# First norm's turn by permuted identity products, its high parts on ScalarE, and the positions of heads 8 to 11 taken off in four pieces

## What was changed

The turn of the first norm is made by matrix products against columns of the identity picked in window order, in two pieces a tile, so PSUM already holds window order. ScalarE writes the high part of part a straight from PSUM; VectorE makes the unrounded value and the low part, image by image. The products of queries and keys go by image pair: both tiles' first pair, then both second pairs. GpSimd forms the low part of the queries' second pair and issues the key moves of heads 0 and 1 ahead of its zeroing of the values' buffer. The positions of heads 8 to 11 are made and taken off PSUM on a new schedule (`REL_STEPS`): one direction and one half at a time, high and low parts in separate steps, with the two PSUM banks exchanged and `relb` 1 after `pv` 0. The block of zeros leaves the `misc` input, and `misc` is loaded ahead of the second part of the weights. Also cut from the diff below is the helper `token_parts`, which is no longer called.

```diff
@@ -88,6 +88,9 @@
 V_FIRST, V_BEFORE = 5, (2, 3, 5)
 BLOCKS_BY_IMAGE = 4
 LEAD = 2 * UNITS
+REL_STEPS = {(0, 0): [("relb", 0)], (1, 5): [("relb", 1)],
+             (0, 4): [("place_hi", 0, 0)], (1, 0): [("place_lo", 0, 0)], (1, 1): [("place_hi", 0, 1)], (1, 4): [("place_lo", 0, 1)],
+             (2, 1): [("place_hi", 1, 0)], (2, 3): [("place_lo", 1, 0)], (2, 4): [("place_hi", 1, 1)], (3, 0): [("place_lo", 1, 1)]}
 RING = 6
 
 COL_LN1, COL_LN2, COL_QK, COL_V, COL_FC1 = 0, 4, 8, 8 + NT, 10 + NT
@@ -115,10 +118,10 @@
         keys[ROW_MASK[n - 1], T:] = np.where(real[n], MASKED, 0)
         queries[n - 1] = win == n
     keys[ROW_MAX] = 1.0
-    misc = np.zeros((128, 128 + GRID + HB), np.float32)
+    misc = np.zeros((128, 128 + HB), np.float32)
 
     misc[:, :128] = np.eye(128)
-    misc[np.arange(128), 128 + GRID + np.arange(128) % HB] = HD ** 0.5
+    misc[np.arange(128), 128 + np.arange(128) % HB] = HD ** 0.5
     return keys, queries, misc
@@ -199,7 +202,7 @@
             uses[b] += 1
             turn[key] = (b, uses[b])
 
-        first = [("norm1", 0), ("norm1", 1), ("norm1", 2), ("norm1", 3), ("qk", 0, 0), ("qk", 0, 1), ("qk", 1, 0), ("qk", 1, 1)]
+        first = [("norm1", 0), ("norm1", 1), ("norm1", 2), ("norm1", 3), ("qk", 0, 0), ("qk", 1, 0), ("qk", 0, 1), ("qk", 1, 1)]
         first += [("rel", d, e) for e in range(2) for d in range(2)] + [("qk", 2, 0), ("qk", 2, 1)]
         first_banks = itertools.cycle(range(8))
         for key in first:
@@ -224,25 +227,20 @@
                     for k, s in zip(V_BEFORE, values[V_FIRST:]):
                         steps.insert(steps.index(("max", 0, k) if k < UNITS else ("maxrow", 0, 0)), s)
                     steps.insert(steps.index(("maxrow", 0, 0)) + 1, ("warm", 0, 0))
-                if n == 0 and u == 0:
-                    steps.append(("relb", 0))
                 steps.append(("score", n, u))
-                if n == 0 and u == 4:
-                    steps.append(("relb", 1))
                 if n and u == PV_AT:
                     steps += [("pv", n - 1, k) for k in range(PV_PARTS)]
+                steps += REL_STEPS.get((n, u), [])
                 if n == NH - 2 and u < 2 * (NT - 1):
                     steps.append(("turn", u // 2, u % 2))
-        for e in range(2):
-            steps.insert(steps.index(("maxrow", e + 1, 0)) + 1, ("place", e))
         steps += [("pv", NH - 1, u) for u in range(PV_PARTS)] + [("turn", NT - 1, k) for k in range(2)]
         kinds = {"v": "v", "max": "spare", "maxrow": "spare", "turn": "spare", "score": "score", "pv": "pv"}
         banks = {"v": (2, 3, 4), "spare": (0, 1, 7), "score": (2, 3, 4), "pv": (5, 6)}
         count = {k: 0 for k in banks}
         for s in steps:
             if s[0] == "relb":
-                take(s, banks["pv"][s[1]])
-            elif s[0] not in ("warm", "place") and (s[0] != "pv" or s[2] == 0):
+                take(s, banks["pv"][1 - s[1]])
+            elif s[0] not in ("warm", "place_hi", "place_lo") and (s[0] != "pv" or s[2] == 0):
                 k = kinds[s[0]]
                 take(s, banks[k][count[k] % len(banks[k])])
                 count[k] += 1
@@ -464,9 +458,9 @@
 
             load_x(0)
             load_x(2)
+            sp.dma_start(misc[:], c_misc).then_inc(misc_loaded, 16)
             for h in range(2):
                 sp.dma_start(w_ab[64 * h:64 * h + 64, 1], w_qkv[CA:C, :]).then_inc(qkv_loaded[1], 16)
-            sp.dma_start(misc[:], c_misc).then_inc(misc_loaded, 16)
             sp.dma_start(cols[:], vec_cols).then_inc(cols_loaded, 16)
             load_bias(sp, 0, 2)
             load_bias(sp, 1, 2)
@@ -525,6 +519,14 @@
             pool.wait_ge(tables_zeroed, 1)
             for j in range(HB):
                 nc.gpsimd.tensor_scalar_mul(rel_table[:, :, 0:OFFS, j], rel_raw[:], head_of_row[:, j:j + 1]).then_inc(rel_placed, 1)
+            pool.wait_ge(full_placed, 1)
+            read(pool, ("qk", 0, 1))
+            at = images(1)
+            for to, of, hi in zip(two_windows(qk_lo[:, 0, at]), two_images(q_full[:, 0, at]), two_windows(qk_hi[:, 0, at])):
+                last = nc.gpsimd.tensor_tensor(to, of, hi, ALU.subtract)
+            last.then_inc(qk_lo_done, 1)
+            move_k(pool, 0)
+            move_k(pool, 1)
             pool.wait_ge(tok_lo_b, B)
             nc.gpsimd.memset(shared[:, half_shared:v_end + NH * VD], 0.0).then_inc(v_zeroed, 1)
             pool.wait_ge(v_zeroed, 1)
@@ -533,14 +535,6 @@
             nc.gpsimd.memset(v_parts[0:HALF, :, 1, :, HD:VD], 1.0).then_inc(v_ones, 1)
             nc.gpsimd.memset(v_parts[0:STRIP, :, 2, :, HD:VD], 1.0).then_inc(v_ones, 1)
             nc.gpsimd.memset(v_pad[0:HALF, :, HD:VD], 1.0).then_inc(v_ones, 1)
-            pool.wait_ge(full_placed, 1)
-            read(pool, ("qk", 0, 1))
-            at = images(1)
-            for to, of, hi in zip(two_windows(qk_lo[:, 0, at]), two_images(q_full[:, 0, at]), two_windows(qk_hi[:, 0, at])):
-                last = nc.gpsimd.tensor_tensor(to, of, hi, ALU.subtract)
-            last.then_inc(qk_lo_done, 1)
-            move_k(pool, 0)
-            move_k(pool, 1)
             for d in range(2):
                 move_rel_lo(pool, 0, d)
                 move_rel_lo(pool, 1, d)
@@ -612,13 +606,16 @@
 
                 b = which + "b"
                 full = tok_full[which][:, c % (B if c < B else 2)]
+                if which == "norm1":
+                    ps = arrive(act, ("norm1a", c))
+                    nc.scalar.activation(tok[:, 0, tokens(c)], ps[:, 0:IMG], ACT.Identity, bias=cols[:, col + 1:col + 2],
+                                         scale=cols[:, col:col + 1]).then_inc(tok_hi_a, 1)
                 if c >= B + 2:
                     act.wait_ge(tok_lo_b, c - 1)
                 ps = arrive(act, (b, c % B))
                 bk, _ = turn[(b, c % B)]
-                for to, of in token_parts(full[0:CB, IMG:2 * IMG], ps[0:CB, 0:IMG], which):
-                    last = nc.scalar.activation(to, of, ACT.Identity, bias=cols[0:CB, col + 3:col + 4], scale=cols[0:CB, col + 2:col + 3])
-                last.then_inc(drained[bk], 1)
+                nc.scalar.activation(full[0:CB, IMG:2 * IMG], ps[0:CB, 0:IMG], ACT.Identity, bias=cols[0:CB, col + 3:col + 4],
+                                     scale=cols[0:CB, col + 2:col + 3]).then_inc(drained[bk], 1)
                 read(act, (b, c % B))
                 nc.scalar.copy(tok[0:CB, 2, tokens(c)], full[0:CB, IMG:2 * IMG]).then_inc(tok_hi_b, 1)
@@ -650,8 +647,9 @@
             for c in range(B):
                 token_hi(c, "norm1", COL_LN1)
             act.wait_ge(biases_placed, 96)
+            act.wait_ge(nothing_set, 1)
             for i in (1, 2):
-                nc.scalar.activation(qk_hi[:, i, T:], zeros, ACT.Identity, bias=qk_bias(i)).then_inc(pad_hi_done, 1)
+                nc.scalar.activation(qk_hi[:, i, T:], nothing[:, 0:GRID], ACT.Identity, bias=qk_bias(i)).then_inc(pad_hi_done, 1)
             for key in first:
                 if key[0] == "norm1":
                     continue
@@ -674,9 +672,9 @@
                         last = nc.scalar.copy(v[0:keys, 3 * c + m, :, 0:HD],
                                               ps[0:keys, (m % 2) * C:(m % 2 + 1) * C].rearrange("p (h d) -> p h d", d=HD))
                     last.then_inc(drained[b], 1)
-                elif s[0] == "place":
-                    for d in range(2):
-                        rel_hi_part(("relb", s[1]), rows_b(d), relb_hi[rows_b(d)], d, s[1], relb_hi_done)
+                elif s[0] == "place_hi":
+                    _, e, d = s
+                    rel_hi_part(("relb", e), rows_b(d), relb_hi[rows_b(d)], d, e, relb_hi_done)
                 elif s[0] == "maxrow":
                     n = s[1]
                     ps = arrive(act, s)
@@ -778,11 +776,13 @@
                 ps = arrive(dve, key)
                 if c >= B + 2:
                     dve.wait_ge(tok_lo_a, c - 1)
-                for to, of in token_parts(full[:, 0:IMG], ps[:, 0:IMG], which):
-                    last = nc.vector.tensor_scalar(to, of, cols[:, col:col + 1], cols[:, col + 1:col + 2], ALU.mult, ALU.add)
-                last.then_inc(drained[b], 1)
+                if which == "norm1":
+                    dve.wait_ge(tok_hi_a, c + 1)
+                nc.vector.tensor_scalar(full[:, 0:IMG], ps[:, 0:IMG], cols[:, col:col + 1], cols[:, col + 1:col + 2],
+                                        ALU.mult, ALU.add).then_inc(drained[b], 1)
                 read(dve, key)
-                nc.vector.tensor_copy(tok[:, 0, tokens(c)], full[:, 0:IMG]).then_inc(tok_hi_a, 1)
+                if which == "norm2":
+                    nc.vector.tensor_copy(tok[:, 0, tokens(c)], full[:, 0:IMG]).then_inc(tok_hi_a, 1)
 
             def token_lo(c, which):
                 full = tok_full[which][:, c % (B if c < B else 2)]
@@ -827,13 +827,12 @@
             normalise(nc.vector, 1, 0)
             normalise(nc.vector, 2, 0)
```

(47 more changed lines are left out.)

## What the kernel has to compute

```python
B, H, W, C = (4, 16, 16, 192)
NH, WS = (12, 14)
...
    qkv = (x.reshape(Bw, S, C) @ qkv_w + qkv_b).reshape(Bw, S, 3, NH, HD)
    ...
    attn = jnp.einsum('bqd,bkd->bqk', q * scale, k)
    ...
    rel_h = jnp.einsum('bhwc,hkc->bhwk', r_q, Rh)
    rel_w = jnp.einsum('bhwc,wkc->bhwk', r_q, Rw)
    attn = (attn.reshape(Bw * NH, WS, WS, WS, WS) + rel_h[:, :, :, :, None] + rel_w[:, :, :, None, :]).reshape(Bw * NH, S, S)
    attn = jax.nn.softmax(attn, axis=-1)
    out = (attn @ v).reshape(Bw, NH, WS, WS, HD).transpose(0, 2, 3, 1, 4)
...
shortcut = x
h = layer_norm(x, ln1_g, ln1_b)
win, Hp, Wp = window_partition(h)
win = attention(win, qkv_w, qkv_b, proj_w, proj_b, rel_pos_h, rel_pos_w)
h = window_unpartition(win, Hp, Wp)
x = shortcut + h
m = layer_norm(x, ln2_g, ln2_b)
m = jax.nn.gelu(m @ fc1_w + fc1_b, approximate=False) @ fc2_w + fc2_b
return x + m
```

## The kernel as it stood

| what | before |
|---|---|
| median of 3 runs | 152.4 us (152.24 to 155.1) |
| the profiled execution, its own time | 152.48 us |
| its span in the trace | 150.7 us |
| PE busy | 135.7 us (90%) |
| DVE busy | 91.7 us (61%) |
| ACT busy | 85.2 us (57%) |
| POOL busy | 60.0 us (40%) |
| mean granted TensorE clock | 0.966 |

### One profiled run, no edit

How to read it: one execution, slowest core, us unless ns; L and a number is a source line. 1 busy time by engine, 2 the same in 40 slices (tenths; PEclk the granted TensorE clock), 3 DMA queues, 4 the chain that set the end, 5 groups by cost and what they waited for, 6 DMA issues and landing times.

```text
span 150.7 us, 3852 instructions
## 1 busy us (share of the span) xinstructions
PE 135.7 (90%) x1471; PEld 110.4 (73%) x1473; DVE 91.7 (61%) x233; ACT 85.2 (57%) x203; POOL 60.0 (40%) x113
## 2 busy tenths in 40 slices
PE   6956499999798799999999999998998999999993
PEld 2433178898677678888888888775775899988992
DVE  0799945836565959776678676332478986810010
ACT  0499624987047184876679777678816283215300
POOL 8449681899995424255662700000005006000000
PEclk9999959999999659999999999999999999999999
DMA  5990999785499441456442000001400000030011
GB/s 153 288 173 1 225 210 205 193 224 169 137 255 257 132 141 62 123 169 204 145 154 85 1 5 3 5 0 18 145 0 0 4 0 0 0 104 4 0 52 52
DMA packets 9362, 15.45 MB, mean 103 GB/s; under 512 B 3152, under 2 KB 6464, under 8 KB 9344
## 3 DMA queue, kind: packets, MB, share of 16 engines
q0 software_dynamic: 2752, 7.91, 22.4%
q1 hardware_dynamic: 5488, 6.55, 15.4%
q10 hardware_dynamic: 1104, 0.74, 2.2%
HBM read 6.04 MB, written 0.79 MB: 45 GB/s over the span
## 4 chain that ended last, share of the span: by engine, by line
PE 68%; ACT 12%; DVE 11%; issue 3%; DMA 3%; ACTq 1%; SPq 0%; DVEq 0%
PE bank L949 18%; PE bank L1174 10%; PE bank L1077 6%; PE bank L1109 5%; PE bank L1045 5%; DVE nm L862 5%; PE bank L973 4%; PE bank L1050 3%; PE bank L1065 3%; DMA x_sb<-x 3%; ACT relb_hi L647 2%; PE bank L1116 2%; PE bank L1161 2%; PE bank L1158 2%; ACT shared L620 2%
## 5 line engine op out<-in xcount | busy, mean ns | idle before, releaser
L862 DVE TENSOR_REDUCE nm<-bank 98x2 fp32r<-98x392 f32 (+1 forms) x72 | 39.1, 597 | 15.1 <-PE bank L1051 8.4
L704 ACT ACTIVATE probs<-bank 98x392 f32<-98x392 f32 (+1 forms) x72 | 31.0, 486 | 15.6 <-ACT nm_row L685 6.4
L394 POOL DMA_DIRECT2D augk<-qk_hi x24 | 11.8, 492 | 20.4 <-PE bank L1085 14.7
L1077 PE MATMUL bank<-augq,augk 128*98 128x196 f32 x96 | 19.2, 285 | 0.4 <-ACT probs L704 0.4
L575 POOL TENSOR_TENSOR x_sb<-x_sb,rows 128x192 f32<-128x192 f32 x8 | 4.7, 616 | 37.2 <-DVE xn L448 37.2
L1045 PE MATMUL bank<-augk,augq 127*98 127x196 f32 x96 | 17.8, 276 | 0.1
L1174 PE MATMUL bank<-probs,shared 128*128 128x192 f32 x96 | 16.1, 326 | 0.0
L1174 PEld LDWEIGHTS bank<-probs,shared 128*128 128x128 f32 x96 | 15.7, 190 | 0.2
L730 ACT ACTIVATE shared<-bank,cols 128x512 f32<-128x512 f32 x12 | 8.0, 689 | 11.8 <-PE bank L949 11.8
L949 PE MATMUL bank<-tok,fc_hi_w 128*128 128x256 f32 (+1 forms) x48 | 13.5, 347 | 0.8 <-DVE tok L785 0.5
L1077 PEld LDWEIGHTS bank<-augq,augk 128*98 128x98 f32 x96 | 12.9, 174 | 1.4 <-ACT probs L704 0.7
(11 more groups left out here) (100 smaller groups left out, 259.5 us busy)
## 6 DMA issues: line engine op xcount, KB each, us to landing
augk<-qk_hi POOLq DMA_DIRECT2D x24, 76.2 KB, 2.3
augq<-qk_hi SPq DMA_DIRECT2D x24, 64.0 KB, 2.5
augk<-c_keys POOLq DMA_DIRECT2D x1, 1525.0 KB, 12.6
augq<-rel_hi SPq DMA_DIRECT2D x16, 64.0 KB, 3.1
augq<-rel_lo POOLq DMA_DIRECT2D x16, 64.0 KB, 3.0
augk<-qk_lo POOLq DMA_DIRECT2D x12, 76.2 KB, 2.3
augq<-qk_lo SPq DMA_DIRECT2D x12, 64.0 KB, 2.5
probs<-w_fc SPq DMA_DIRECT2D x1, 576.0 KB, 4.1
```

The source lines that it names most:

```text
L394: eng.dma_start(to.bitcast(F32), of.bitcast(F32)).then_inc(moved, 16)
L704: nc.scalar.activation(e[0:rows_, at], ps[0:rows_, 0:at.stop - at.start], ACT.Exp, scale=HD ** -0.5).then_inc(drained[b], 1)
L862: nc.vector.tensor_reduce(to, src.rearrange("p (s k) -> p s k", s=2), AX, ALU.max, negate=True).then_inc(drained[b], 1)
L1077: ins = nc.tensor.matmul(ps[0:HALF, half * GRID:(half + 1) * GRID], part(k, u, half), q[:, u * IMG:u * IMG + GRID], start=True, stop=True)
```

## Measured

New time over old: 1.0334, so slower.

| | before | after |
|---|---|---|
| median | 153.75 us (4 runs) | 157.86 us (156.97 to 158.87, 4 runs) |
| ratio, 95% interval | | 1.0334 (1.0261 to 1.0407) |
| profiled execution, its span | 152.48 us, 150.7 us | 157.36 us, 155.5 us |
| DVE, ACT, POOL busy | 91.7, 85.2, 60.0 us | 90.0, 86.0, 60.0 us |
| PE busy, mean granted clock | 135.7 us, 0.966 | 139.8 us, 0.956 |

The change made the kernel 3.3% slower. The runs of one kernel fall in two groups (for the kernel before 152.2 to 154.7 us and 155.1 to 158.2 us over all its runs), and ratios are taken between runs of the lower group.

What follows compares the result with a forecast made beforehand. The prediction took TensorE's wait for tokens in the first stage and its stall at the taking off of heads 8 to 11 as the bounds: 152.4 - 0.9 - 3.3 = 148.2 us, range 145.3 to 150.9 us.

Steps and rivals of the forecast that it cites:

- TensorE would wait for tokens, and shorter reads would start the dense products 2 us earlier: First stage: TensorE waits on VectorE's strided reads; one contiguous read an image would end the products about 2 us earlier.
- The zeroing would take back most of the front's gain: Ahead of the first maxima: GpSimd's 2.31 us zeroing, now before the low positions' moves, would let little gain through.
- A front gain of 0.9 us: First stage up to the first maxima: 0.9 us gained from the products ending about 2 us earlier.
- The stall at heads 1 and 2 and the half clock behind it: Taking off heads 8 to 11: 1.6 us stall plus 3.4 us lost clock, 3.3 of 5.0 us counted as gain.
- The strongest way to the other side: First stage: TensorE idles 2 us behind the zeroing, clock halves, VectorE's pieces hold the maxima; both gains lost, 153.5 us.

## Afterwards

### Why the prediction was wrong

The main cause of the slower time: TensorE took 10.53 us for the 64 records of the identity products, at half clock for most of them, where the transposes had taken 2.56 us in 16 records at full clock. This held up every token behind them, and the position products came 3.1 us late. With the new order and ScalarE's extra work on top, the moves that build the first heads' operands came 5.6 us late, the first maxima 4.97 us, and the kernel ended 4.8 us late. In a kernel with the zeroing, the first position products and the product order as before, identity products in place of transposes raised the time from 151.94 and 152.02 us in the two fastest runs to 154.71 to 155.68 us in the six fastest, by 2.2%, and the median from 155.50 to 157.57 us. The half clock is a large part of it, 3.6 us of the 8.0 us that the turn grew by. Put alone into the kernel before and profiled at full clock, the same products took 6.92 us, the products of queries and keys ended 1.5 us sooner than before, and that run took 153.79 us. The rest of the 3.3% is of the new order and schedule, with smaller parts that the runs tell less sharply.

Point by point:

- **TensorE would wait for tokens, and shorter reads would start the dense products 2 us earlier.** This is the step that failed first. VectorE's read did shrink from 0.73 to 0.55 us and it was busy for 5.05 us instead of 8.64 us between 10 and 19 us, but the sum had no term for TensorE's side. Each turned tile part was one record of 160 ns (2.56 us / 16); as two products it was four records, 433 ns at full clock (6.92 us / 16, in the kernel before with the identity products alone) and 658 ns in the kernel after, whose granted clock was 0.5 for most of the turn. An engine that was idle in that stage became the one that bounds it. The prediction also read the dense products as starting at 18.69 us. That is the run of the last 13. Seven of the 20 had already run in three bursts from 12.93 us on, and the clock was at half for part of the 13 (0.57 between 19 and 23 us). The Trainium skill, in "TensorE: Matmul & The Clock Gate" (Terms), says that LDWEIGHTS and MATMUL gained a transpose mode that is 4 times faster for FP32, and in "FP8 and Floating Point Precision" (TensorE Precision Notes) that a true FP32 product takes four passes; the trace agrees in direction, with 2.7 times the time of a transposed part at full clock (433 against 160 ns).
- **The zeroing would take back most of the front's gain.** The place was right: the low positions' moves stood behind it, at 35.68 us. But the term was sized on a gain that never came. With the zeroing back in GpSimd's idle time the first maxima came 1.0 us sooner and the ratio went from 1.033 to 1.023, with overlapping intervals.
- **A front gain of 0.9 us.** The front lost 4.97 us. Besides the turn, the prediction passed over what starts SyncE's query moves. With transposes and zeroing both back, the position products started 1.0 us earlier than before, yet the query moves 1.5 us later, TensorE was idle for 3.21 us ahead of the first maxima and lost part of its clock, and the kernel took 157.0 us. The queries' second half, on which these moves wait, was made third. With the old order back as well the moves came 0.5 us sooner (24.88 to 24.40 us), still 1.0 us later than before. There GpSimd waited 1.21 us for ScalarE, which had ended its work on the tokens at 18.3 us instead of 15.5 us because it also wrote the high parts of part a. No run takes that extra work back alone, so its price stays open.
- **The stall at heads 1 and 2 and the half clock behind it, 5.0 us, of which 3.3 us would be gained.** This is the second step that failed. Between the rows of maxima of heads 0 and 3 the kernel after is 1.44 us shorter, and by head 5 only 0.13 us is left. The old stall of 1.58 us went, but the half clock was moved and not removed. It stood from 50 to 57 us before and stands from 49 to 52 us after, behind a new wait of 1.18 us. The prediction called the work "the same" and read only its pieces, not its places. The first position products had filled the flight of the first row of maxima; put behind the first score they left TensorE waiting for the DMA and then came on top, and heads 0 and 1 moved apart by 2.04 us. With this one step put back the median fell from 157.01 to 155.20 us. The late pieces and the bank that they hold cost 1.31 us between heads 3 and 5, which only the traces show. With the pieces alone the fastest run took 152.21 us, against 152.61 to 153.25 us for the fastest three of the kernel before.
- **The strongest way to the other side, 153.5 us.** Half of it came true: TensorE waited behind the zeroing (1.55 us ahead of the first maxima) and the clock did fall, but in the turn and behind the first score. It assumed that the products would end early, and they ended late.

Whether anything of the change is worth keeping stays open. With transposes, zeroing, first position products and product order all as before, and ScalarE's high parts, the image-by-image order and the pieces left, the ratio is 0.9892 (0.9823 to 0.9962), but it rests on two of six runs; the median, 155.50 us, is above the 154.28 us of the kernel before beside it.

### What to carry to other kernels

A layout done "for free" in a matrix product has to be priced on TensorE by records and passes, also where TensorE is idle: an idle engine at the head of a chain is free only up to its slack. When work on the path is split or moved, look at what its old place was hiding (here the flight of a 4 KB DMA) and at which queue starts on its result, and price the place as well as the length. Before a shorter step between two marks is called a gain, check that the same work lies between them in both kernels. Where the end of one stage is a queue of small DMAs, follow the first issue of that queue; the end of the products moved by one amount and the first issue by another.

### What the runs showed of the hardware

The granted clock fell to half while TensorE was fully busy. These are the windows of the kernel after (stretch, length and busy us by engine with counts, clock, DMA share, GB/s):

```profile
10.00:11.00 1.00, 1.00 (x12) 0.97 (x12) 0.16 (x1) 1.00 (x4) 0.40 (x2) 1.00 0.55 146
11.00:12.00 1.00, 1.00 (x8) 0.96 (x8) 0.00 (x0) 1.00 (x4) 1.00 (x3) 0.64 0.02 5
12.00:13.00 1.00, 1.00 (x8) 1.00 (x8) 0.92 (x2) 0.97 (x3) 1.00 (x4) 0.50 0.00 0
...
20.00:21.00 1.00, 1.00 (x4) 0.30 (x2) 0.42 (x1) 0.97 (x4) 0.00 (x0) 0.50 1.13 200
21.00:22.00 1.00, 1.00 (x5) 0.74 (x4) 0.00 (x0) 0.22 (x1) 0.00 (x0) 0.74 1.29 215
22.00:23.00 1.00, 1.00 (x6) 0.82 (x5) 0.00 (x0) 0.13 (x1) 0.00 (x0) 1.00 1.24 205
```

It was 1.00 (2.4 GHz) before and in the first 2 us of the products, 0.50 (1.2 GHz) through the rest of them with TensorE busy for all of each stretch, and rose again after the bf16 products that began at 19.41 us. The same fall stood in four of the five profiled kernels with identity products; in the fifth the same 64 records ran at 1.00. So what the turn costs is between 6.92 and 11.32 us. What TensorE did ahead of the turn differs. It had been idle for 1.60 to 2.63 us in the four and for 1.11 us in the fifth. Of the six profiled kernels with transposes, five had been idle for 0.64 to 1.50 us and kept the full clock there, and the one that had been idle for 3.15 us fell to half. No run varied this gap alone, so whether it decides stays open. The Trainium skill, in "TensorE: Matmul & The Clock Gate" (What's actually happening), says that the throttled state is the default and activity releases it; here the profile's busy share of 1.00 went with the throttled state, so a busy engine in the page of a profile was no sign of a full clock.

The DMA of one row of maxima, 4 KB, was on the chain of waits for 2.0 to 5.5 us (2.01 and 3.86 us in the kernel after, 5.49 us in the kernel with transposes, zeroing, first position products and product order back). In the kernel before the same row's DMA was hidden: the stall that the change removed at head 1 had stood just where the second row travels.
